# Gated MLP of a two-layer decoder: wider silu rounds under the up projection, peak and down in one stage

## What was changed

In `mlp_front`, round one's 48 rounds stand 4/3 product apart instead of 52/48, the gate is loaded and rounded in halves (four half buffers in the same space), and the magnitude is taken of the rounded gate instead of the raw one. Round two is done for the first `N2 = 24` pairs only, one under each product from `i = 166` on. `mlp_product` and `mlp_down` become one stage, `mlp_back`: its first half does round two of the other 24 pairs (sigmoid on ScalarE, rounding on GpSimd, product on VectorE) beside the peak of the products; every fifth pair takes the peak by two signed reductions on VectorE instead of magnitudes on ScalarE. Raw tiles have four buffers, the down weights are loaded during the first half and behind it, the loops are written out, and the integer product is one instruction instead of two. `sigmoid_u16` and `find_scale` are unchanged.

```diff
 # gated_mlp
-            mlp_product(nc, spill, silu_q, *tools)
-            mlp_down(nc, spill, silu_q, up_w, x_in, x_out, gate, scale, inv)
+            mlp_back(nc, spill, silu_q, up_w, x_in, x_out, gate, *tools, N2)     # N2 = B * IT // 4
 # mlp_front
-        FIRST, LAST = 2, 54
-        SECOND, END = 56, NI
-        first_at = [NI + FIRST + r * (LAST - FIRST) // NPAIR for r in range(NPAIR)]
-        second_at = [NI + SECOND + r * (END - SECOND) // NPAIR for r in range(NPAIR)]
+        first_at = [NI + 3 + r * 4 // 3 for r in range(NPAIR)]
+        second_at = [NI + 70 + r for r in range(N2)] + [None] * (NPAIR - N2)
+        def half(n):
+            return work[:, 1 + n % 4 // 2, n % 2 * S:(n % 2 + 1) * S]
 # load_gate, on the queue of SyncE
-                if r >= 2:
-                    sp.wait_ge(s_cell, r - 1)
-                    sp.wait_ge(s_abs, r - 1)
-                sp.dma_start(work[:, 1 + r % 2].rearrange("p (k t) -> p k t", k=2), spilled(0, r)
-                             ).then_inc(s_raw[r % 2], 16)
+                if n >= 4:
+                    sp.wait_ge(s_cell, n - 3)
+                sp.dma_start(half(n), spilled(0, n // 2)[:, n % 2]).then_inc(s_raw[n % 4], 16)
-                    if max(first_at[r] - 2, NI) == i:
-                        load_gate(r)
+                    if max(first_at[r] - 3, NI) == i:
+                        load_gate(2 * r)
+                        load_gate(2 * r + 1)
 # gate_cells (GpSimd), magnitude (ScalarE)
-                pool.tensor_scalar(cells(r), work[:, 1 + r % 2], inv["gate"][:], None, ALU.mult).then_inc(s_cell, 1)
+                for n in (2 * r, 2 * r + 1):
+                    pool.wait_ge(s_raw[n % 4], (n // 4 + 1) * 16)
+                    pool.tensor_scalar(cells(r)[:, n % 2 * S:(n % 2 + 1) * S], half(n), inv["gate"][:], None,
+                                       ALU.mult).then_inc(s_cell, 1)
-                act.activation(gabs[:, r % 2], work[:, 1 + r % 2], ACT.Abs, scale=inv["gate"][:]).then_inc(s_abs, 1)
+                act.activation(gabs[:, r % 2], cells(r), ACT.Abs).then_inc(s_abs, 1)
 # mlp_back, in place of mlp_product and mlp_down (NR = 4, TAIL = 24, NPAIR = 48)
+        INT = [t * 11 // 6 for t in range(TAIL)]
+        SIG = [max(0, i - 2) for i in INT]
+        def signed(n):
+            return n % 5 == 4
...
+            for n in range(NPAIR):                                   # ScalarE
+                for t in range(TAIL):
+                    if SIG[t] == n:
+                        sigmoid(t)                                   # waits for the rounding of t - 2
+                if not signed(n):
+                    silu_magnitude(n)                                # waits for the peak of n - 2
+                    up_magnitude(n)
...
+            for t in range(TAIL):                                    # GpSimd
+                pool.wait_ge(s_sig, t + 1)
+                if t >= 2:
+                    pool.wait_ge(s_silu, t - 1)
+                sigmoid_u16(pool, sig[:, t % 2], sig_q[:, t % 2]).then_inc(s_sig_q, 1)
+            pool.wait_ge(s_top, 1)
+            pool.partition_all_reduce(peak_all[:, 0:1], peak[:, 0:1], P, bass.bass_isa.ReduceOp.max).then_inc(s_all, 1)
...
+            def pair_top(n):                                         # VectorE
+                if signed(n):
+                    dve.wait_ge(s_raw[n % NR], (n // NR + 1) * 16)
+                    dve.tensor_scalar(up_q[:, n % 2], raw[:, n % NR], inv["up"][:], None, ALU.mult).then_inc(s_up, 1)
...
+                    dve.tensor_tensor_reduce(dump, cells(n) if signed(n) else sabs[:, n % 2], up_q[:, n % 2],
+                                             1.0 - 2.0 * k, 0.0, ALU.mult, ALU.max,
+                                             pair_peak[:, k, n:n + 1]).then_inc(s_peak, 1)
+            for n in range(NPAIR):
+                for t in range(TAIL):
+                    if INT[t] == n:
+                        silu_to_int(t)
+                pair_top(n)
...
+            find_scale(dve, link, "out", peak_all[:, 0:1], mix[:, 0:1])
+            product(0)
...
+            for n in range(NPAIR):
+                b, c = n // NP, n % NP
+                if n + 1 < NPAIR:
+                    product(n + 1)         # prod_q = up_q * inv["out"] * cells(n), one instruction
+                to_lo(n)
+                if n + 2 < NPAIR:
+                    up_to_int(n + 2)
+                if b and c < ST:
+                    take_out(b - 1, c)     # waits for its own output tile only
```

More of the change, by code:

```diff
@@ L1079, in find_scale @@
                 link(dve.tensor_tensor(inv[name][:], mix[:, 2:3], unit, ALU.mult))
+        N2 = B * IT // 4
         tools = (scale, inv, peak, peak_all, mix, find_scale)
@@ L1088, in gated_mlp @@
             silu_q = ctx.enter_context(nc.sbuf_tensor("m_silu_q", [P, NQ, 4 * S], I16))
-            mlp_front(nc, h_in, hmax_in, weights, ident_in, early, up_w, silu_q, spill, *tools)
-            mlp_product(nc, spill, silu_q, *tools)
-            mlp_down(nc, spill, silu_q, up_w, x_in, x_out, gate, scale, inv)
+            mlp_front(nc, h_in, hmax_in, weights, ident_in, early, up_w, silu_q, spill, *tools, N2)
+            mlp_back(nc, spill, silu_q, up_w, x_in, x_out, gate, *tools, N2)
 def sigmoid_u16(dve, sig, out):
@@ L1119, in front_early, with mlp_front @@
     return gate_w, raw_w, wi, wq, down_w, h_tile, ht_int, ident, amax, step, rstep
-def mlp_front(nc, h_in, hmax_in, weights, ident_in, early, up_w, silu_q, spill, scale, inv, peak, peak_all, mix, find_scale):
+def mlp_front(nc, h_in, hmax_in, weights, ident_in, early, up_w, silu_q, spill, scale, inv, peak, peak_all, mix, find_scale, N2):
     with ExitStack() as ctx:
@@ L1184, in mlp_front @@
         s_gate_scale = sem("s_gate_scale")
-        s_raw = [sem("s_raw0"), sem("s_raw1")]
+        s_raw = [sem(f"s_raw{i}") for i in range(4)]
         s_cell = sem("s_cell")
@@ L1272, in store, with load_gate @@
                 sp.dma_start(spilled(m, p), out[:, p % 2]).then_inc(s_store[p % 2], 16)
-            def load_gate(r):
-                if r == 0:
+            def load_gate(n):
+                if n == 0:
                     for u in range(2):
                         sp.wait_ge(s_store[u], NPAIR // 2 * 16)
-                if r >= 2:
-                    sp.wait_ge(s_cell, r - 1)
-                    sp.wait_ge(s_abs, r - 1)
-                sp.dma_start(work[:, 1 + r % 2].rearrange("p (k t) -> p k t", k=2), spilled(0, r)
-                             ).then_inc(s_raw[r % 2], 16)
+                if n >= 4:
+                    sp.wait_ge(s_cell, n - 3)
+                sp.dma_start(half(n), spilled(0, n // 2)[:, n % 2]).then_inc(s_raw[n % 4], 16)
             load_unit(0)
@@ L1398, in sigmoid @@
                 if n < NPAIR:
-                    act.wait_ge(s_cell, r + 1)
+                    act.wait_ge(s_cell, 2 * r + 2)
                     if n:
@@ L1405, in sigmoid @@
                     act.wait_ge(*rounded(NPAIR - 1))
-                    act.wait_ge(s_cell, NPAIR)
+                    act.wait_ge(s_cell, 2 * NPAIR)
                 act.activation(work[:, 0 if n < NPAIR else r % 3], cells(r), ACT.Sigmoid,
@@ L1560, in _ @@
                     overall("silu", 2, pair_peak[:], mix[:, 0:1])
-            silu_to_int(NPAIR - 1)
+            silu_to_int(N2 - 1)
             dve.wait_ge(s_peak, 2 * NPAIR)
@@ L1614, in _, with mlp_back @@
                         turn_tile((b + 1) * ST + t)
-def mlp_product(nc, spill, silu_q, scale, inv, peak, peak_all, mix, find_scale):
+def mlp_back(nc, spill, silu_q, up_w, x_in, x_out, gate, scale, inv, peak, peak_all, mix, find_scale, N2):
     with ExitStack() as ctx:
         def sb(name, shape, dt=F32):
-            return ctx.enter_context(nc.sbuf_tensor("mp_" + name, shape, dt))
-        sem = stage_semaphores(nc, ctx, "mp_")
+            return ctx.enter_context(nc.sbuf_tensor("b_" + name, shape, dt))
+        sem = stage_semaphores(nc, ctx, "b_")
         W = 2 * S
[L1626 to L1632, removed]
+        NP = IT // 2
+        NPAIR = B * NP
+        NR = 4
+        TAIL = NPAIR - N2
+        wd = [w[:].rearrange("p d i -> p (d i)").rearrange("p (i o) -> p i o", i=IT) for w in up_w]
+        raw = sb("raw", [P, NR, W])
+        up_q = sb("up_q", [P, 2, W], I16)
+        prod_q = sb("prod_q", [P, 2, W], I16)
+        sig_q = sb("sig_q", [P, 2, W], U16)
+        sig = sb("sig", [P, 2, W])
+        p_hi = sb("p_hi", [P, 2, 2, S], F32R)
+        p_lo = sb("p_lo", [P, 2, 2, S], F32R)
+        x_new = sb("x_new", [P, ST, D])
+        pair_peak = sb("pair_peak", [P, 2, NPAIR])
+        gate_col = sb("gate_col", [P, 1])
+        tanh_g = sb("tanh_g", [P, 1])
+        factor = sb("factor", [P, 1])
+        pd = ctx.enter_context(nc.psum_tensor("b_pd", [P, 2, ST, 512], F32))
+        dump = pd[:, 0, 0:2, :].rearrange("p t d -> p (t d)")
+        uabs, sabs = up_q, prod_q
+        s_raw = [sem(f"s_raw{i}") for i in range(NR)]
```

(262 more changed lines are left out.)

2 lines of the change are left out of this document (removed).

## What the kernel has to compute

```python
def act_qdq(x):
    scale = jnp.maximum(jnp.max(jnp.abs(x)) / qmax, 1e-12)        # qmax = 32767
    return jnp.clip(jnp.round(x / scale), -qmax - 1.0, qmax) * scale
def fixed_qdq_u16(x):
    return jnp.clip(jnp.round(x * 65536.0), 0.0, 65535.0) / 65536.0
x = act_qdq(x)
up = act_qdq(x @ lpbq_dequant(w_up).T)
gate = act_qdq(x @ lpbq_dequant(w_gate).T)
sig = fixed_qdq_u16(jax.nn.sigmoid(gate))
gate = act_qdq(gate * sig)                                       # silu
o = act_qdq(gate * up)
return o @ lpbq_dequant(w_down).T
```

## Baseline

| what | value |
|---|---|
| median of three runs | 4559.38 us |
| the profiled execution's own time | 4563.54 us |
| its span | 4561.8 us |
| busy: TensorE (PE) | 3710.4 us, 81% |
| busy: VectorE (DVE) | 2356.8 us, 52% |
| busy: ScalarE (ACT) | 1605.0 us, 35% |
| busy: GpSimd (POOL) | 1520.4 us, 33% |
| granted TensorE clock, mean | 0.892 |

### One profiled run, no edit

The page is one execution under the profiler, slowest core; times in us unless marked ns, Lnnn a source line. Parts: engine busy times, 40 slices in busy tenths (PEclk is TensorE's granted clock), DMA queues, the critical chain, the costliest instruction groups (busy, mean ns, idle before and its releaser), DMA issues. The chain is left out here.

```text
span 4561.8 us, 54251 instructions
## 1 busy us (share of the span) xinstructions
PE 3710.4 (81%) x18745; PEld 2608.9 (57%) x18745; DVE 2356.8 (52%) x4237; ACT 1605.0 (35%) x2607; POOL 1520.4 (33%) x1328
## 2 busy tenths in 40 slices
PE   6999999967997791299599999997609999999990
PEld 3444444425885570288355555553608888888870
DVE  5676666645555595477466666665102222222224
ACT  3444444422335566311133333343103322333220
POOL 2666666542116600000233333332152122222205
PEclk9999999979998895699699999998559999999995
DMA  3333333323555534454333333333111221122218
GB/s 119 90 101 99 101 100 102 84 82 117 178 175 164 168 113 160 174 161 154 124 80 102 103 103 102 102 82 104 55 52 72 85 85 41 70 85 85 85 30 299
DMA packets 232824, 500.33 MB, mean 110 GB/s; under 512 B 44448, under 2 KB 63088, under 8 KB 227248
## 3 DMA queue, kind: packets, MB, share of 16 engines
q1 hardware_dynamic: 218656, 458.74, 32.0%
q0 software_dynamic: 13968, 39.11, 2.6%
HBM read 264.27 MB, written 132.23 MB: 87 GB/s over the span
## 5 line engine op out<-in xcount | busy, mean ns | idle before, releaser
L417 ACT ACTIVATE a_probs<-a_pst 128x512 f32<-128x512 f32 (+3 forms) x1024 | 462.5, 503 | 988.5 <-PE a_pst L936 518.6
L673 DVE TENSOR_REDUCE a_negmax<-a_pa 128x2 f32<-128x1024 f32 x256 | 313.7, 1226 | 253.9 <-PE a_pa L919 253.4
L936 PE MATMUL a_pst<-a_q_stack,a_k_stack 97*128 97x512 f32 (+3 forms) x1024 | 376.4, 430 | 30.3 <-issue 17.7
L548 POOL TENSOR_TENSOR a_acc<-a_acc,a_probs 128x512 f32<-128x512 f32 x256 | 321.4, 1288 | 147.4 <-ACT a_probs L417 147.4
L670 DVE CUSTOM_DVE_ANT_0 a_pa<-a_pa,a_mask_row 128x384 f32<-128x384 f32 (+2 forms) x512 | 225.3, 482 | 265.8 <-PE a_pa L919 265.3
L936 PEld LDWEIGHTS a_pst<-a_q_stack,a_k_stack 97*128 97x128 f32 x1024 | 184.0, 194 | 261.8 <-ACT a_probs L417 163.2
L2323 PE MATMUL e_ph<-e_xt_hi,e_w_hi 128*128 128x320 f32 x1024 | 317.1, 310 | 14.7 <-POOL e_w_lo L2224 14.7
L2289 DVE TENSOR_TENSOR e_g_lo<-e_g,e_g_hi 128x640 fp32r<-128x640 f32 x128 | 149.1, 1174 | 343.8 <-ACT e_g_hi L2256 343.8
L2323 PE MATMUL e_ph<-e_xt_lo,e_w_hi 128*128 128x320 f32 x1024 | 316.9, 310 | 0.0
L2323 PE MATMUL e_ph<-e_xt_hi,e_w_lo 128*128 128x320 f32 x1024 | 316.9, 309 | 0.0
L1849 PE MATMUL md_pd<-m_up_hi,md_p_hi 128*128 128x512 f32 x384 | 150.5, 392 | 186.6 <-DVE md_p_lo L1799 186.6
(11 more groups left out here) (257 smaller groups left out, 9093.1 us busy)
## 6 DMA issues: line engine op xcount, KB each, us to landing
a_q_stack<-a_qk_hi SPq DMA_DIRECT2D x512, 64.0 KB, 2.0
a_k_stack<-a_qk_hi SPq DMA_DIRECT2D x512, 64.0 KB, 2.0
e_raw<-in_w SPq DMA_DIRECT2D x16, 2048.0 KB, 13.2
gate_raw<-f_out SPq DMA_DIRECT2D x48, 512.0 KB, 2.7
f_work<-gate_raw SPq DMA_DIRECT2D x48, 512.0 KB, 4.5
up_raw<-f_out SPq DMA_DIRECT2D x48, 512.0 KB, 4.1
mp_raw<-up_raw SPq DMA_DIRECT2D x48, 512.0 KB, 4.2
md_raw<-up_raw SPq DMA_DIRECT2D x48, 512.0 KB, 4.0
```

The costliest lines, as they stand in the source:

```text
L417: act.activation(probs[:, k % 2, j, 0:(q1 - q0) * P], pst[:, n % NS, q0 * P:q1 * P], ACT.Exp, scale=SCALE).then_inc(s_exp, 1)
L548: pool.tensor_tensor(acc[:, j, :], probs[:, 0, j, :] if k == 1 else acc[:, j, :], probs[:, k % 2, j, :], ALU.add).then_inc(s_add_p, 1)
L673: dve.tensor_reduce(negmax[:, j:j + 2, q:q + 1], pa[:], AX.X, ALU.max).then_inc(s_max, 1)
L936: mm = pe.matmul(out[:, q0 * P:q1 * P], k_stack[0:NR, y % 2, j, k * P:(k + 1) * P], q_stack[0:NR, y % 2, j, q0 * P:q1 * P], start=True, st ...
```

## Measured

Change in run time: -2.5%.

| | before | after |
|---|---|---|
| median time, same chips | 4559.45 us | 4439.66 us (4433.43 to 4466.1) |
| ratio | | 0.9746, interval 0.9712 to 0.9781 |
| up, first to last product | 363.3 us | 278.3 us |
| TensorE's wait from up to down | 186.6 us | 156.3 us |
| down, first to last matmul | 263.3 us | 263.9 us |

The changed kernel is 120 us faster. The profiled execution took 4466.1 us and is the longest of its four: its experts, which the change doesn't touch, took 17 us more than in the trace of before, at a lower granted clock (0.95 against 0.97 there). The attention behind the MLP loads its output weights at 2073.6 us instead of 2193.5 us, 119.9 us earlier.

What follows compares the result with a forecast made beforehand. Round one's gate loads were taken to set the pace under up, losing about 104 us of TensorE; savings of 82 + 27 + 3 = 112 us gave 4447 us, between 4408 and 4492, with chance 0.93 for faster.

Steps and rivals of the forecast that it cites:

- 82 under up: Up projection with silu under it: freeing gate buffers and spreading rounds over 64 products saves about 82 us.
- 27 between up and down: TensorE's 186.6 us wait between up and down: about 160 of 187 us remain, 27 us saved.
- 3 at the end: End of down, freed per tile, gives 3 us; down itself stays TensorE's.
- The prediction's own terms for up: Up: 245 us and 44 products made 364 us before; 64 products at 2.95 us and 32 at 2.8 make 279.
- the pace of 2.7 us per product: Up: TensorE running free retires 222 matmuls in 50 us, 2.7 us for a product of 12.
- this mechanism: Round one: GpSimd waits 95.5 us, mostly for gate loads whose two buffers ScalarE's magnitude frees; about 104 us of TensorE lost.
- the cure: Round one: the gate pass itself frees the buffer, in halves, and rounds spread over 64 products, 173 us at TensorE's pace.
- GpSimd's 149 us: Round one under up: GpSimd's work put at 149 us, against 173 us at TensorE's pace.
- the guessed 2.95 us: Up: estimated time per product over the 64 products with round one under them, all four engines near full.
- the way to slower: GpSimd needs 5 us a round beside VectorE, first half stretches past 200 us: about 4575 us; chance of slower 0.04.
- 160 us left: Between up and down: weights load under the first half, so about 160 us of TensorE's 187 us wait remain.
- The first half was put at 132 us: New first half before down: VectorE 112 us, ScalarE 117 us, taken as 132 us with engines waiting for each other.

## Looking back

### Why the prediction was right, with one of its causes wrong

**The size and the place.** 112 us were forecast (82 under up, 27 between up and down, 3 at the end); 120 us were measured. In the two traces up's first to last product is 85 us shorter, TensorE's wait before down 30 us and the end of down 9 us: 124 us, less 4 us by which up began later in the trace of after. The prediction's own terms for up, 364 us before and 279 us after, differ by 85 us and not by the 82 us that it carried on; with 85 its sum is 115 us.

**The main cause: round one's gate loads, worth about 60 of the 85 us under up.** Before, a round of silu under the up projection waited for its gate tile: GpSimd stood idle for the load for 88.3 us, and the in-order engines held TensorE with it, at 125 matmuls in 50 us where it retires 222 when nothing holds it: TensorE waited 63.3 us for ScalarE's copies, and ScalarE's sigmoids 102.8 us for GpSimd. After, the wait for the load is 12.4 us, TensorE waits 11.0 us and retires 203. Of the 85 us, 54.5 us are idle time of TensorE and 30.5 us its busy time (298.4 to 267.9 us, at a granted clock of 0.92 and then 1.00); the prediction counted both as time lost, by the pace of 2.7 us per product, without naming the clock.

The prediction had this mechanism. It gave the cure as freeing the buffer with the gate pass, in halves. The halves added nothing: with whole tiles instead, all else as in the change, the kernel took 4437.4 us against 4439.7 us with halves, and up 270.4 us against 278.3. What worked is a pair of which the prediction named one. The buffer must be freed by the gate pass instead of by ScalarE's magnitude, and the load must stand three products ahead of its round instead of two, a number in the diff that was passed over. Within the changed kernel, with whole tiles, the time, up, and GpSimd's wait for the loads:

| | loads two ahead | three ahead |
|---|---|---|
| freed by the magnitude | 4499.9 us, up 335.9 us, wait 99.9 us | 4490.4 us, up 325.5 us, wait 88.4 us |
| freed by the gate pass | 4490.2 us, up 321.3 us, wait 94.4 us | 4437.4 us, up 270.4 us, wait 38.7 us |

Either alone gives about 10 us of the time, near the noise; both give 62 us, and 65.5 us of up. SyncE issues in program order: two products ahead, the load stands behind the store of an up product, whose copy stands on ScalarE behind the sigmoid of an earlier round, which waits for GpSimd's gate pass, which waits for its load. In the trace of the run with whole tiles, freed by the gate pass and loaded two products ahead, a buffer lay free for 3.5 us before its load left behind such a store. Three ahead in the kernel before, with nothing else changed, gave nothing (4560.0 us against 4562.7), for there the magnitude still held the buffer: in that run the queue stood 192 us before gate loads for it.

**The spread.** With the old spacing of the rounds and the new loads the kernel took 4467.1 us: up 300.3 us against 278.3. So the spread is worth 22 us of up beside the new loads. With the old loads the spread and the halved round two made up 335.9 us from 363.3, 27 us of the 85; the loads are the other 58.

**GpSimd's 149 us.** This term was too small for halves. A half took 1.896 us where half of 3.108 is 1.55 us, so 180.6 us in all; whole tiles with the same early loads took 146.2 us. The 48 rounds took 192 us, 4.0 us each, which is 3.0 us per product; the guessed 2.95 us absorbed it. Part of the growth is the halving: the shortest half took 1.553 us, more than half of the shortest whole pass (2.836 us), which makes 13 us for 48 rounds. The rest goes with VectorE: the 81 halves that ran beside the two-input reduction of a pair's peak took 1.94 us in the mean, the other 15 took 1.66 us. So GpSimd and VectorE did slow each other, which was the way to slower that the prediction named at 5 us a round; it came to 4.0 us.

**Between up and down.** The sum was near, 160 us left against 156.3, but its terms were not, and that they cancelled is luck. The first half was put at 132 us; from peak to peak it took 146.9 us, as long as the old peak stage (144.8 us). What lies outside it was left at 28 us and took 9.4. VectorE is busy for 123.4 of 146.9 us in the first half, against 67.6 of 144.8 before: half of round two came in where VectorE had been idle. What grew: 24 silu products took 1.702 us each instead of 1.281, the signed reductions 1.534 us instead of 1.225, and the first product began 16 us after up's peak, since the first sigmoid waited for the gate column's load. What shrank lies outside: 24 us between the products' peak and the first down matmul, and 8 us before up's peak, where VectorE no longer trails TensorE. Loading the down weights after the peak again, and waiting for all of them, put 14.5 of the 24 us back (4459.2 us in all); the other 10 us no run took apart.

**The end of down.** 9 us instead of 3; by the traces the residual tiles are loaded early into four buffers and each output tile is taken as it ends, so the last store leaves 1 us after the last matmul's start instead of 11.

### What to carry to other kernels

When an engine waits for a load, look at the load's own issue: it waits for its buffer and for its turn in the issuing queue, and mending one alone may show little or nothing. Take the reader that frees the buffer last, and the blocking wait that stands ahead of the load in its queue, together. Work moved into a stage costs little where the trace shows the engine idle there, but price it by how it runs beside its new neighbours.

### What the runs showed of the hardware

A VectorE product of two SBUF tensors took 1.281 us (1.273 to 1.287) with GpSimd idle and 1.702 us in the mean (median 2.044) beside GpSimd's roundings of 3.9 us. The Trainium skill ("SBUF — State Buffer", "Who interferes with whom") says that a VectorE instruction with two SBUF inputs contends with a GpSimd instruction that reads SBUF, and calls the ports that they share an exclusive lock. The trace agrees that they meet, not that the later one waits for the whole of the other: one product began 0.07 us after the first of two roundings that took 7.52 us together, and was done in 2.05 us. One that began 3.09 us into a rounding of 3.92 us took 1.28 us, as with GpSimd idle.

GpSimd's pass over half the elements took 61% of the whole one's time in the mean (1.896 of 3.108 us), and 55% by the shortest of each (1.553 of 2.836 us). The Trainium skill ("Perfetto Trace Analysis", "GPSIMD Engine Instruction") advises to time GpSimd by the spacing of instructions and not by their spans. Here both agree: six halves in a row filled 11.52 us, 1.92 us each.

```profile
1445.39 11.52 POOL L1347 TENSOR_SCALAR m_silu_q<-f_work,m_inv_gate 128x512 int16<-128x512 f32 x6 [1.00 <-DMA f_work<-gate_raw]
```
